# Mixture of experts: dense over all tokens, or tokens sorted into 23 slot tiles with gathered weights

**Profile.** How to read it: one execution, slowest core, us unless ns; L and a number is a source line. 1 busy time by engine, 2 the same in 40 slices (tenths; PEclk the granted TensorE clock), 3 DMA queues, 4 the chain that set the end, 5 groups by cost and what they waited for, 6 DMA issues and landing times. The chain is left out here.

```text
span 1265.6 us, 14552 instructions
## 1 busy us (share of the span) xinstructions
PE 1111.3 (88%) x5639; PEld 679.4 (54%) x5654; DVE 601.8 (48%) x1269; ACT 394.3 (31%) x630; POOL 65.2 (5%) x82
## 2 busy tenths in 40 slices
PE   1799999998599999999587647899769999999997
PEld 0333333333366666667233315655537888888886
DVE  4222222222524535534569975989943433334443
ACT  1100000001365654435387721334332222222210
POOL 2200000000200000000000362000000000000000
PEclk9899999999789999999798977799879999999998
DMA  7999999942601110000100004000010111111001
GB/s 294 414 405 399 392 394 391 400 201 105 259 8 67 60 75 1 1 1 2 61 1 1 1 0 184 1 1 1 1 50 1 50 50 50 50 50 51 1 1 66
DMA packets 18339, 143.62 MB, mean 113 GB/s; under 512 B 3439, under 2 KB 3439, under 8 KB 11488
## 3 DMA queue, kind: packets, MB, share of 16 engines
q1 hardware_dynamic: 17136, 142.52, 28.5%
q10 hardware_dynamic: 1136, 0.18, 0.1%
HBM read 140.46 MB, written 2.10 MB: 113 GB/s over the span
## 5 line engine op out<-in xcount | busy, mean ns | idle before, releaser
L1740 DVE TENSOR_TENSOR f_hl<-f_hp,f_hh 128x512 fp32r<-128x512 f32 x36 | 24.9, 692 | 163.4 <-ACT f_hh L1778 163.4
L608 PE MATMUL a_en<-a_ctT,a_xnT 128*64 128x512 f32 x384 | 90.3, 613 | 8.4 <-ACT a_xnT L544 8.4
L1769 ACT ACTIVATE f_sa<-f_a 128x512 f32<-128x512 f32 x36 | 21.6, 599 | 233.4 <-PE f_a L1791 233.4
L651 PE MATMUL a_out<-a_ctx,a_a 128*64 128x512 f32 (+1 forms) x416 | 91.1, 594 | 0.0
L808 DVE TENSOR_REDUCE b_nmax<-b_sc 128x1 f32<-128x512 f32 x64 | 44.2, 691 | 69.4 <-PE b_sc L917 69.4
L935 PEld LDWEIGHTS b_av<-b_vT,b_wT 128*128 128x128 f32 x512 | 62.8, 193 | 22.6 <-ACT b_wT L861 18.7
L935 PE MATMUL b_av<-b_vT,b_wT 128*128 128x64 f32 x512 | 71.2, 283 | 0.0
L854 ACT ACTIVATE b_wts<-b_sc,b_nmax 128x512 f32<-128x512 f32 x64 | 44.0, 687 | 63.0 <-DVE b_nmax L808 63.0
L651 PEld LDWEIGHTS a_out<-a_ctx,a_a 128*64 128x64 f32 (+1 forms) x416 | 29.2, 137 | 61.5 <-issue 61.5
L1791 PE MATMUL f_y<-exp_wh,f_hh 128*128 128x512 f32 x144 | 58.8, 409 | 3.6 <-DVE X L1728 3.0
L638 PE MATMUL a_wsb<-a_ctx,a_wz 128*32 128x512 f32 (+1 forms) x416 | 57.9, 596 | 0.8 <-ACT a_wrow_out L561 0.8
(11 more groups left out here) (311 smaller groups left out, 2056.8 us busy)
## 6 DMA issues: line engine op xcount, KB each, us to landing
a_ctT<-in_ctxT SPq DMA_DIRECT2D x24, 2048.0 KB, 17.4
a_ctx<-in_ctx SPq DMA_DIRECT2D x16, 3072.0 KB
exp_raw<-in_m SPq DMA_DIRECT2D x27, 512.0 KB, 4.8
b_tern_raw<-in_f SPq DMA_DIRECT2D x4, 2048.0 KB, 8.0
a_ctL<-in_ctxL SPq DMA_DIRECT2D x8, 260.0 KB, 18.2
a_ctx<-in_ctx SPq DMA_DIRECT2D x16, 130.0 KB
X<-in_x SPq DMA_DIRECT2D x2, 1024.0 KB, 11.0
e_wqkv<-in_wqkv SPq DMA_DIRECT2D x1, 1536.0 KB, 6.6
```

The lines of the kernel that those rows point to most:

```text
L608: last = nc.tensor.matmul(en[h * T:(h + 1) * T, 512 * c:512 * c + chunk_cols(c)], xnT[:, k, b * T:(b + 1) * T], moving(p, h, c, k), start= ...
L651: last = nc.tensor.matmul(out[h * T:(h + 1) * T, :], a2[0:rows, i, h * T:(h + 1) * T], ctx[0:rows, (2 * p + h) % CS, i, :], start=(i == 0) ...
L1740: V.tensor_tensor(hl[:, j % 2, c, :], hp[:, u % 2, :], hh[:, j % 2, c, :].bitcast(F32), ALU.subtract)\
L1769: A.activation(sa[:, u % 2, :], pa[u % 2][:], ACT.Silu).then_inc(s_sa, 1)
```

**Starting point.**

| | before |
|---|---|
| time, median of 3 runs | 1267.44 us (1262.92 to 1274.24) |
| profiled execution, its own time | 1267.32 us |
| its span | 1265.6 us |
| TensorE busy (PE) | 1111.3 us, 88% |
| TensorE weight loads (PEld) | 679.4 us |
| VectorE busy (DVE) | 601.8 us |
| ScalarE busy (ACT) | 394.3 us |
| GpSimd busy (POOL) | 65.2 us |
| mean granted TensorE clock | 0.943 of full |
| moved by DMA | 143.62 MB |

**Task.**

```python
xt = layernorm(x).reshape(1024, 512)
scores = softmax(xt @ gate_w.T)                        # 1024 x 8
_, idx = top_k(scores + gate_b, 2)
dw = zeros((1024, 8)).at[arange(1024)[:, None], idx].add(take_along_axis(scores, idx, 1))
h = silu(einsum('td,eid->tei', xt, W1)) * einsum('td,eid->tei', xt, W3)   # W1, W3: 8 x 256 x 512
y = einsum('tei,edi,te->td', h, W2, dw)                # W2: 8 x 512 x 256
z = silu(xt @ Ws1.T) * (xt @ Ws3.T) @ Ws2.T            # shared expert, inner width 256
x = x + y + z
```

**Patch.** The shared expert stays dense. For the eight others every token takes two slots in a list that is sorted by expert, each expert's part rounded up to tiles of 128 slots; (2048 - 8) / 128 rounded down, and 8 more, makes NT = 23 tiles, of which all are always computed. The ranks within an expert come from matmuls with a triangular matrix of ones, the slots and each tile's expert from short VectorE operations. GpSimd scatters the normalised tokens to the slots in DRAM (`x_slots`, zeroed in phase c by 23 stores) and gathers the weights of each tile (128 rows of 12 KB) by index into one of RS = 3 raw buffers. The up product of a tile is made of split operands as before, now with 128 tokens stationary and 512 weight columns moving. Its result is transposed back, and the down product is a plain fp32 matmul that reads the weights in the raw buffer. Tile results go to DRAM (`y_slots`), and after all tiles GpSimd gathers two rows for each token, which VectorE weights and adds.

```diff
+        @block.sync
+            def load_tile(t):
+                if t >= 3:
+                    sp.wait_ge(s_tx, t - 2)
+                sp.dma_start(xg[:, t % 3, :], exp.xs[t * P:(t + 1) * P, :]).then_inc(s_xg[t % 3], 16)
+            def store_tile(t):
+                sp.wait_ge(s_yb, t + 1)
+                sp.dma_start(ys[t * P:(t + 1) * P, :], yb[:, t % 3, :]).then_inc(s_ys[t % 3], 16)
+            sp.wait_ge(s_scat, 16 * 2 * NP)
+            for t in range(3):
+                load_tile(t)
+            for t in range(NT):
+                if t + 3 < NT:
+                    load_tile(t + 3)
+                store_tile(t)
...
+        @block.gpsimd
+            def gather_weights(t):
+                n = t + 1
+                if n == RS:
+                    pool.wait_ge(s_dl, 1)
+                elif n > RS:
+                    pool.wait_ge(s_ty, n - RS)
+                pool.indirect_dma_start(exp.raw[:, n % RS, :], None, w["experts"],
+                                        bass.IndirectOffsetOnAxis(ap=wix[:, t:t + 1], axis=0)).then_inc(s_raw[n % RS], 16)
+            pool.wait_ge(s_slot, 1)
+            for q in range(2 * NP):
+                pool.indirect_dma_start(exp.xs, bass.IndirectOffsetOnAxis(ap=slots[:, q:q + 1], axis=0),
+                                        norm.xn[:, q % NP, :], None).then_inc(s_scat, 16)
+                if q == NP - 1:
+                    pool.wait_ge(s_wix, 1)
+                    gather_weights(0)
+            for t in range(1, NT):
+                gather_weights(t)
+            for i in range(3):
+                pool.wait_ge(s_ys[i], 16 * len(range(i, NT, 3)))
+            for p in range(NP):
+                for r in range(2):
+                    q = r * NP + p
+                    pool.indirect_dma_start(yg[r][:, p, :], None, ys,
+                                            bass.IndirectOffsetOnAxis(ap=slots[:, q:q + 1], axis=0)).then_inc(s_yg[p], 16)
...
+        @block.scalar
+            def high_weights(t, c):
+                if t >= 2:
+                    act.wait_ge(s_u, t - 1)
...
+                exp.high(nc, act, t + 1, c)
+            def tile_y(t):
+                act.wait_ge(s_ty, t + 1)
+                if t >= 3:
+                    act.wait_ge(s_ys[t % 3], 16 * (t // 3))
+                A.activation(yb[:, t % 3, :], py[t % 2][:], ACT.Copy).then_inc(s_yb, 1)
...
+            for t in range(NT + 1):
+                if t >= 1:
+                    tile_h(t - 1)
+                if t < NT:
+                    tile_silu(t)
+                if t + 2 < NT:
+                    tile_high(t + 2)
+                    for c in range(2):
+                        high_weights(t + 2, c)
+                if t >= 1:
+                    tile_y(t - 1)
...
+        @block.tensor
+            def transpose_tile(t):
+                pe.wait_ge(s_xg[t % 3], 16 * (t // 3 + 1))
...
+                for k in range(KC):
+                    last = nc.tensor.transpose(pa[t % 2][:, k * P:(k + 1) * P], xg[:, t % 3, k * P:(k + 1) * P], g.ident[:])
+                last.then_inc(s_tx, 1)
+            def down(t):
+                pe.wait_ge(s_thh, t + 1)
...
+                for c in range(IC):
+                    c0 = 2 * KC * 256 + c * D
+                    last = nc.tensor.matmul(py[t % 2][:], hT[:, t % 2, c, :], exp.raw[:, (t + 1) % RS, c0:c0 + D],
+                                            start=(c == 0), stop=(c == IC - 1))
+                last.then_inc(s_ty, 1)
...
+            logits()
+            shared_up(0)
+            shared_up(1)
+            rank()
+            shared_up(2)
+            shared_down(0)
+            shared_up(3)
+            shared_down(1)
+            transpose_tile(0)
+            transpose_tile(1)
+            for t in range(NT + 1):
+                if t < NT:
+                    up(t, 0)
+                if t >= 1:
+                    transpose_h(t - 1)
+                if t < NT:
+                    up(t, 1)
+                if t + 2 < NT:
+                    transpose_tile(t + 2)
+                if t >= 1:
+                    down(t - 1)
```

More of the change, by code:

```diff
@@ L7 @@
 BF16 = mybir.dt.bfloat16
+U32 = mybir.dt.uint32
 ALU = mybir.AluOpType
@@ L22 @@
 NEG = -1.0e30
+NE = 8
+NT = (2 * NP * P - NE) // P + NE
 class Shared:
@@ L691, in __init__ @@
         self.gb = sb("gb", [P, self.NE])
-        self.s_raw = [sem(f"raw{i}") for i in range(2)]
+        self.xs = xs
+        self.s_raw = [sem(f"raw{i}") for i in range(self.RS)]
+        self.s_shared = sem("shared_raw")
         self.s_gw, self.s_gh, self.s_gl = sem("gate"), sem("gate_high"), sem("gate_low")
-        self.s_wh, self.s_wl = sem("weights_high"), sem("weights_low")
+        self.s_uh, self.s_ul = sem("up_weights_high"), sem("up_weights_low")
+        self.s_dh, self.s_dl = sem("down_weights_high"), sem("down_weights_low")
     def load_gate(self, sp, w):
@@ L698, in load_gate, with load_shared @@
         sp.dma_start(self.gb[:], w["gate_b"].to_broadcast([P, self.NE])).then_inc(self.s_gw, 16)
[L700 to L706, removed]
+    def load_shared(self, sp, w):
+        sp.dma_start(self.raw[:, 0, :], w["shared"]).then_inc(self.s_shared, 16)
     def gate_high(self, nc, act):
@@ L714, in gate_low, with high, low @@
         nc.vector.tensor_tensor(self.gl[:], self.graw[:], self.gh[:].bitcast(F32), ALU.subtract).then_inc(self.s_gl, 1)
[L716 to L723, removed]
+    def high(self, nc, act, n, c):
+        if c == 0:
+            if n == 0:
+                act.wait_ge(self.s_shared, 16)
+            else:
+                act.wait_ge(self.s_raw[n % self.RS], 16 * len(range(n, 0, -self.RS)))
+        cols = slice(c * 1024, c * 1024 + 1024)
+        nc.scalar.activation(self.wh[:, n % 2, cols], self.raw[:, n % self.RS, cols], ACT.Copy)            .then_inc(self.s_uh if c < 2 else self.s_dh, 1)
+    def low(self, nc, dve, n, c):
+        if c < 2:
+            dve.wait_ge(self.s_uh, 2 * n + c + 1)
+        else:
+            dve.wait_ge(self.s_dh, n + 1)
+        cols = slice(c * 1024, c * 1024 + 1024)
+        nc.vector.tensor_tensor(self.wl[:, n % 2, cols], self.raw[:, n % self.RS, cols],
+                                self.wh[:, n % 2, cols].bitcast(F32), ALU.subtract)            .then_inc(self.s_ul if c < 2 else self.s_dl, 1)
 def phase_b(nc, g, w, tern):
@@ L1350, in _ @@
             exp.load_gate(sp, w)
-            for e in range(2):
-                exp.load(sp, w, e)
+            exp.load_shared(sp, w)
         @block.gpsimd
@@ L1462, in _ @@
                     exp.gate_low(nc, dve)
-                    exp.low(nc, dve, 0)
+                    for c in range(3):
+                        exp.low(nc, dve, 0, c)
             dve.wait_ge(s_x, NP)
@@ L1519, in _ @@
                     exp.gate_high(nc, act)
-                    exp.high(nc, act, 0)
+                    for c in range(3):
+                        exp.high(nc, act, 0, c)
         @block.tensor
@@ L1644, in phase_f @@
     sb, ps, sem = ph.sb, ph.ps, ph.sem
[L1645 to L1649, removed]
-    m8 = sb("m8", [P, NP])
+    NE, IC, RS, wh, wl, gh, gl, gb = exp.NE, exp.IC, exp.RS, exp.wh, exp.wl, exp.gh, exp.gl, exp.gb
+    s_ul, s_dl, s_raw = exp.s_ul, exp.s_dl, exp.s_raw
+    G = NP * NE
+    oh = sb("oh", [P, 2, G])
+    sc, bi, tt = sb("sc", [P, G]), sb("bi", [P, G]), sb("tt", [P, 2, G])
+    i8, one8 = sb("i8", [P, NE]), sb("one8", [P, NE])
+    m8 = sb("m8", [P, NP])
+    ch_w = sb("ch_w", [P, 2 * NP])
+    mk = sb("mk", [P, G + 1], BF16)
+    tri, onesb = sb("tri", [P, P], BF16), sb("onesb", [P, P], BF16)
+    nt, end, first = sb("nt", [P, NE]), sb("end", [P, NE]), sb("first", [P, NE])
+    slot = sb("slot", [P, G])
+    slotf = sb("slotf", [P, 2 * NP])
+    slots = sb("slots", [P, 2 * NP], U32)
+    tix, te = sb("tix", [P, NT]), sb("te", [P, NT])
+    ge = sb("ge", [P, NT, NE - 1])
+    pix = sb("pix", [P, 1])
+    wix = sb("wix", [P, NT], U32)
     lgT = sb("lgT", [NE, NP * P])
@@ L1657, in phase_f, with per_tile, per_expert, grid @@
     py = [ps(f"y{i}", [P, 512]) for i in range(4)]
-    norm = Norm(ph, g, pa, split=True)
-    s_d = sem("dve_chain")
+    norm = Norm(ph, g, pa, split=True, keep=True)
+    yg = [t[:].rearrange("p k n -> p (k n)").bitcast(F32).rearrange("p (a n) -> p a n", n=D)
+          for t in (norm.xnT, norm.xnL)]
+    ys = nc.dram_tensor("y_slots", [NT * P, D], F32, kind="Internal").ap()
+    s_d, s_pc = sem("dve_chain"), sem("pool_constants")
     s_lg, s_ls, s_le = sem("logits_psum"), sem("logits"), sem("gate_exp")
     s_lt, s_ltc = sem("logitsT_psum"), sem("logitsT")
+    s_mk, s_rk, s_rkr, s_slot, s_wix = (sem(n) for n in ("chosen", "rank_psum", "rank_read", "slots", "tile_experts"))
     s_a, s_b, s_sa, s_hp, s_hh, s_hl, s_y, s_x = (
         sem(n) for n in ("a_psum", "b_psum", "silu", "product", "h_high", "h_low", "y_psum", "x"))
-    NU = NX * 2 * IC
+    s_scat, s_xg = sem("scattered"), [sem(f"tile{i}") for i in range(3)]
```

(212 more changed lines are left out.)

123 lines of the change are left out of this document (92 added, 31 removed).

**After the run.** Change in run time: +11.0%.

| | before | after |
|---|---|---|
| time, median | 1269.27 us (4 runs) | 1407.13 us (1404.8 to 1415.83, 4 runs) |
| ratio after / before | | 1.1102, 95% interval 1.1031 to 1.1172 |
| span of the profiled execution | 1265.6 us | 1406.3 us |
| PE / PEld busy | 1111.3 / 679.4 us | 1015.1 / 567.1 us |
| DVE / ACT / POOL busy | 601.8 / 394.3 / 65.2 us | 583.6 / 420.2 / 120.5 us |

TensorE is busy for 96 us less, and the kernel takes 138 us more. Up to about 950 us the two traces run alike. This is one period of the tile loop after the change, from the chain of waits between 1194 and 1214 us (start us, us, what). It answers to the earlier trace rows, where the chain was TensorE alone.

The account below looks back on a forecast made before the run. A serial tile loop was taken to bound the kernel: first down product near 1014 us, 20 periods of 15.5 adding 310, last two tiles 12, tail 28, giving 1364; with a clock allowance 1370 us, range 1310 to 1435.

Parts of the forecast that it names:

- end of the first down product: Start of the tile loop: 948.7 plus logits 5.5, shared expert 33, stalls about 12, first tile 14, so near 1014 us.
- twenty periods: The serial tile loop after the first down product: 20 periods of 15.5 us add 310 us.
- x load: In each period, SyncE's load of x tile t+3, issued only after `tile_y(t-1)`: 2.0 us.
- The dependence loop: Tile loop: gather of t+2 waits for down product of t-1; ScalarE, SyncE and TensorE orders make it serial, 15.5 us.
- a period: One turn of the tile loop: gather, conversions, eviction, x load, transposes, two fp32 products and handoffs, 15.5 us.
- gather of 1.5 MB: Weight gather in each period: 7.6 us, from 6.6 by a plain load and an estimated 1 for indirect issue.
- four transposes: TensorE's transposes of tile t+3, ahead of `down(t)` in each period: 0.9 us.
- two fp32 products: The plain fp32 down product of a tile on TensorE, in each period: 1.85 us, since four took 3.70.
- stores, y gathers, output: Behind the loop: stores, sixteen y gathers (4 MB, estimated 12 us overlapped to 32 one by one) and output, 28 us.
- lower clock: TensorE idles over half of each period and its clock may drop, as 0.77 between 900 and 960: 1364 raised to 1370.
- The way to the other side: Gathers run ahead of the loop, a tile costs TensorE's 6 us: about 1175 us; faster by over 1% had 0.06.
- The index: In each weight gather, the indirect issue was estimated to add 1 us to a plain load's 6.6.

**Why the prediction was right.**

The forecast was 1370 us with a range of 1310 to 1435, slower; measured were 1407.13 us, a ratio of 1.110.

**The main cause.** The sorted expert stage replaces 265 us of dense products, in which TensorE never waited, by 23 tiles that need only about 6 us of TensorE each but came 17.2 us apart: from the end of the first down product at 1021.1 us to that of the 21st at 1364.2 are twenty periods in 343.1 us. The down product in plain fp32 reads the raw weight buffer to the very end of a tile, so with three buffers the next gather (the load of one tile's 1.5 MB of weights by index) starts only behind it; and the in-order queues add an eviction, an x load of 256 KB and its transposes to the same loop. Taking both ties away, with the same tiles, bytes and products (a fourth raw buffer, and the x loads issued two tiles earlier), gave 1200.90 us, 206 us under the changed kernel and 0.944 of the kernel before. The x loads alone gave 1345.4 us, the fourth buffer alone 1305.73.

The loop is not the whole of the loss. The profiled executions are 141 us apart. From the end of the first down product to that of the last the loop takes 352 us, 87 more than the dense products that it replaced. Ahead of it, from the phase's first products on, the changed kernel needs 71 us (shared expert, ranks, scatters and the first tile) where the dense one needs 48 (the shared expert and what does not belong to its equal halves), so 23 more. Behind it stores, y gathers and output take 33 us where the dense kernel had 4, so 29 more. These 52 us are what sorting costs around the loop, the first tile included, and no run here takes them away.

**The dependence loop.** The prediction read the loop out of the diff: down product, gather, conversions, eviction, x load, transposes, down product. The trace after shows just this, in this order, in 17.70 us in one period, with nothing else on the chain but a store's issue and handoffs. The Trainium skill ("DMA: Bandwidth & Descriptors", section "Anatomy of one DMA — SWDGE (gpsimd) path") fits such a DMA as 2.0 us plus the bytes at 436 GB/s, an estimate of 5.6 us for 1.57 MB; the trace has 7.1 to 7.2 from the issue, which holds 0.94 us of GpSimd, and a plain load in the gather's place took 6.8, so the measured figures stand.

**The sizes.** This is the sum against the trace (us); the terms of a period are those of the one from 1194.49 us:

| term | forecast | measured |
|---|---|---|
| gather of 1.5 MB | 7.6 | 7.1 |
| two conversions | 2.0 | 2.0 |
| eviction | 0.6 | 0.5 |
| x load | 2.0 | 2.8 |
| four transposes | 0.9 | 1.1 |
| two fp32 products | 1.85 | 3.4 |
| handoffs | 0.5 | 0.8 |
| a period | 15.5 | 17.7, and 17.2 in the mean of twenty |
| end of the first down product | 1014 | 1021.1 |
| twenty periods | 310 | 343.1 |
| last two tiles | 12 | 8.7 |
| stores, y gathers, output | 28 | 33.4 |
| sum | 1364 | 1406.3 |

The term that was most mis-sized is the down product, the two fp32 products: it was put at 1.85 us. TensorE stands idle for 9.4 us ahead of the transposes of this period; by the end of the wait the granted clock is 0.50 (1.2 GHz), and it still is in the down product, which takes 3.43 us. It takes 2.00 where the loop hardly waits and the clock is 1.00 (2.4 GHz). Over the twenty periods it took from 2.71 to 3.78 us on the chain, 3.05 in the mean: 21 us in all over what it would take at 2.00, and 24 over the forecast's 1.85. The prediction saw a lower clock coming and allowed 6 us for it. The Trainium skill ("TensorE: Matmul & The Clock Gate", section "What's actually happening") says that the idle state is the throttled one and activity releases it; the traces agree, with 0.50 before and 1.00 some microseconds into the up products. The x load was taken as short as a store of the same size (2.0 us); the loads of x tiles take 2.8, which is 14 us over nineteen periods (the twentieth has none). Four transposes were put at 0.9, though the row that was read has eight in 2.17 us, so 1.1 for four, as measured. The gather was put 0.4 us too long on average, 8 us the other way.

**The way to the other side.** It was said that the time would be near 1175 us if the gathers ran ahead of the loop. As made they do not, but where they were made to, the kernel took 1200.90 us: a tile then costs 6.3 us where two tiles were read, 6.5 in the mean, near the 6 of the sum. TensorE's own work in it is 5.5 us; the rest is wait, with the DMA engines busy at 0.93. So the idea of the change was sound, and its buffers and its order of issue lost it.

**The index.** One microsecond was added for the gather being indirect. Plain loads, which leave out the choice of the expert, took 6.8 us in its place against 7.2 and left the time at 1404.75 us: the index was not the issue.

**Ahead of the loop and behind it.** The part before the first down product was 7 us longer than summed. The x load that the first tile waits for stands there on the chain with 10.21 us, against 2.8 later: it was issued at 999.19 us, behind weight gathers of 996.95 and 998.22. The end was 5 us longer: sixteen y gathers leave GpSimd every 1.25 us at best (0.95 and a gap of 0.30), one after another, 20.1 us from the first issue to the last. The chain runs through GpSimd's issues up to the fourteenth, 17.4 us behind the first, which lands 5.7 us later. Up to there the issues set the tail, not the bytes.

**What to carry to other kernels.**

Before work is taken off a busy engine, write down when each buffer becomes free again and which in-order queue stands between that moment and the next load: a loop of load, convert, use, free costs its whole length divided by the periods that it may span, however little arithmetic is in it. An operand that is used raw at the end of a tile saves a conversion but holds its buffer for the whole tile; count one buffer more for it, and then look for the next loop: here the fourth buffer alone left one of 14 us through the eviction and the x load. Issue small loads ahead of large ones rather than at the same event, and price TensorE at its lower clock where it comes out of a long wait.

**What the runs showed of the hardware that was not expected.**

- With four raw buffers, a 256 KB load that was issued 0.75 us behind a 1.5 MB gather took 8.5 us to land, against 2.8 alone, though the two were issued by different engines. The Trainium skill ("DMA: Bandwidth & Descriptors", section "Queues, rings and completion order") says that each DMA engine takes turns between the queues, a packet at a time. The trace agrees: between 1133 and 1134 us each of the two queues moved 19 of the profile's packets, 0.23 MB of the gather's and 0.04 MB of the load's. A row is 12 KB in the gather and 2 KB in the load, and each has 128 of them, so by such turns the load of a sixth of the bytes ends with the gather. That wider rows in the load would bring it back sooner is an inference; no run tries it.
- The changed kernel moved about 120 GB/s in its loop, and with four buffers and earlier x loads 328. That is not because one gather cannot use the DMA engines: alone, it reached 362 GB/s at a share of 0.87 (1197 to 1199 us). It is because the gathers were 17 us apart and took 7.2. Issued every 6.3 us, so that each overlaps the next a little, they take 7.5.
- In the changed kernel an indirect DMA of 128 rows holds GpSimd for about 1 us, whether its rows are 2 KB or 12 KB: in the mean 0.98 for the scatters, 0.94 for the weight gathers and 1.03 for the y gathers.
- TensorE's granted clock does not fall with the first idle microsecond: in the period read above it was still 1.00 some 4 us into the wait. It was 0.50 in the 4.5 us of transposes and down product that followed the wait.
